# Two-layer graph attention on Trainium2: scores between the query/key pieces, attend ahead of the output product in the drain

## The chip, the cores and the metric

One core of a Trainium2 chip runs the whole program. The metric is device time in microseconds of one execution. TensorE (PE) multiplies, VectorE (DVE) and ScalarE (ACT) work on what it leaves in PSUM, GpSimd (POOL) works in SBUF, and SyncE (SP) issues the DMAs.

## The reference, cut to what matters

64 graphs of 128 nodes with 384 features pass through two attention layers of 12 heads (32 features each). `adj` masks and biases the first layer and biases the second.

```python
h = jnp.maximum(_layernorm(x, axis=-1), 0.0)
# layer 0
q, k, v = (split_heads(h @ W + b) for W, b in ...)
scores = einsum('bhqd,bhkd->bhqk', q, k) / sqrt(32) + beta * adj      # -9e15 where adj is 0
x = x + merge(einsum('bhqk,bhkd->bhqd', softmax(scores), v))
# layer 1, on the new x
h = jnp.maximum(_layernorm(x, axis=-1), 0.0)
scores = einsum('bqhd,bkhd->bhqk', h @ Wq.T, h @ Wk.T) * 384**-0.5 + 2 * adj
out = merge(einsum('bhqk,bkhd->bqhd', softmax(scores), h @ Wv.T + bv))
x = x + out @ Wo.T + bo
```

## The kernel before

The work is 128 passes, one for each graph in each layer; pass k belongs to layer 0 for k < 64 and to layer 1 above. Every engine runs its own `step(t)` for t up to 137, in an order that is written out by hand. In step t an engine works on several passes at once, each at its own distance: values and query/key of pass t, scores of t-4 (`SCORE`), the exponential of t-5 (`EXP`), the low halves of the probabilities of t-6 (`LOW`), attend of t-7 (`ATTEND`), normalising of t-8 (`LATE`), output product and y of t-9 (`OUT`), the store of t-10 (`STORE`). Steps 128 to 137 are the drain: there is no pass t any more.

Products are made in fp16 with a high and a low half of each operand, three matmuls for each (`split_product`, L978, matmuls at L984, a bias row at L981). Query and key of four graphs are made over four steps in two pieces each: `project(t, 0)` is 512 columns wide into `ps_qk`, `project(t, 1)` 256 wide into `ps_v`. ScalarE writes the high half of a piece (`qk_high`, L564 in layer 0), VectorE the low half (`qk_low`, L734), and `project_values(t + 1)` waits for the low half of the second piece, since both use `ps_v`. `project(t, 1)` itself waits for VectorE's low half of the values (`values_low`, L717).

`score` (L1046) fills `ps_s`; it waits until VectorE has taken the scores of the pass before. VectorE reduces each of the 12 heads with the bias and finds its maximum (`scores_and_tops`, L759), in two groups of six: `s_top_last` for heads 6 to 11, `s_top_first` for 0 to 5. GpSimd turns the maxima of the last six into `log_top` (L418) and subtracts them from the first six (`shift`, L411). ScalarE does the exponentials (L574, six of them; L581) and the high halves (`high_last` L589, `high_first` L595). GpSimd makes the low halves, `low_last` (L430) and `low_first` (L424), 128x768 each. SyncE transposes each half by DMA (`turn_probs`, L291) into one of two buffers of `probsT`, and `attend` (L1064) waits for both.

VectorE then takes the reciprocal of the sums (L787), normalises (L812 into `h_rows` for passes from 120, `DRAINED`), TensorE turns the rows (`turn_attn`, L975), ScalarE and VectorE write the halves of `attnT` (L604, `attn_low` L824), TensorE multiplies by the output weights (`project_out`) and VectorE adds the input rows (`finish`, L837, it sets `s_out`). `project_out(k)` in the drain waits for `finish(k - 1)`, since it writes the same bank. Once in four steps GpSimd also runs the `normaliser` (L395 to L404).

## Time and profile before

| | us |
|---|---|
| median of 3 runs | 984.78 |
| lowest, highest | 983.56, 985.2 |
| the profiled execution's own time | 979.73 |
| its span, first to last instruction | 978.0 |
| TensorE busy | 939.1 (96%) |
| VectorE busy | 854.2 (87%) |
| ScalarE busy | 864.1 (88%) |
| GpSimd busy | 877.9 (90%) |
| mean granted clock of TensorE, share of full | 0.992 |

All rows below are from the one profiled execution. Its time is 5.05 us below the median of the runs, so differences are read inside it and then put on the median. Matmuls overlap in the records, so the start of the next group, not the end of a row, tells how long one took. A row of the timeline gives start, length, engine, line, operation, what it writes and reads, and in brackets the idle time ahead of it with what ended it.

### The profile page before, as it was taken

Reading aid. Unit: us, or ns where it says so; the run is one execution under the profiler, and the core shown is the slowest. Engines: PE = TensorE matmul, PEld = TensorE weight load, DVE = VectorE, ACT = ScalarE, POOL = GpSimd, SP = SyncE. Lnnn points to the kernel's source line nnn. Section 1 sums busy time; section 2 is a strip of 40 time slices with the busy share of each in tenths; the row PEclk is TensorE's granted clock in tenths of the full one; section 3 lists DMA queues with packets and bytes.
Section 4 is the critical chain, followed back from the end, with each engine's and each line's share of the span. In section 5 each row is a group of like instructions: output and inputs, shape, how many; then the busy total and the mean of one; then the engine's idle time right before and its main releaser. Section 6 shows DMA issues by size and latency. Waiting matters only on the chain.

```text
span 978.0 us, 38582 instructions
## 1 busy us (share of the span) xinstructions
PE 939.1 (96%) x13732; PEld 622.4 (64%) x13732; DVE 854.2 (87%) x4438; ACT 864.1 (88%) x1865; POOL 877.9 (90%) x900
## 2 busy tenths in 40 slices
PE   6999999999999999999989999999999999999976
PEld 3566666666666666665656666666666666666653
DVE  6789999999989999989788999898989999988783
ACT  5799999999999999989888888888888888888781
POOL 4699999999999999999999999999999999998792
PEclk9999999999999999999999999999999999999998
DMA  9189999999999999998899999999999999989985
GB/s 290 66 160 174 200 183 192 191 198 190 189 197 185 184 202 187 190 192 163 167 192 181 183 183 185 191 184 184 196 182 188 189 183 187 184 160 161 159 163 120
DMA packets 504198, 177.43 MB, mean 181 GB/s; under 512 B 451908, under 2 KB 504008, under 8 KB 504008
## 3 DMA queue, kind: packets, MB, share of 16 engines
q1 hardware_dynamic: 504008, 174.98, 93.4%
q8 instruction: 109, 1.79, 0.8%
q14 instruction: 81, 0.66, 0.2%
HBM read 38.09 MB, written 25.17 MB: 65 GB/s over the span
## 4 chain that ended last, share of the span: by engine, by line
PE 72%; POOL 13%; DMA 5%; DVE 4%; issue 3%; ACT 2%; SPq 0%; DVEq 0%; POOLq 0%; ACTq 0%
PE ps_qk L984 28%; PE ps_v L984 24%; PE ps_o L1064 9%; PE ps_s L1046 6%; DMA probsT<-probs 4%; POOL probs L424 4%; POOL probs L430 4%; PE ps_turn L975 3%; POOL scores L411 3%; DVE scores L759 1%; POOL y L436 1%; POOL rstd L400 1%; PE ps_v L981 1%; DMA scores<-in_L_gnn_Wv_dram 1%; POOL log_top L418 1%
## 5 line engine op out<-in xcount | busy, mean ns | idle before, releaser
L759 DVE CUSTOM_DVE_ANT_0 scores<-ps_s,bias 128x128 f32<-128x128 f32 x1536 | 340.5, 284 | 0.1
L984 PE MATMUL ps_qk<-hT,w 128*128 128x512 f16 x1152 | 270.2, 380 | 0.0
L574 ACT ACTIVATE scores<-scores,log_top 128x128 f32<-128x128 f32 x768 | 237.4, 392 | 5.0 <-POOL log_top L418 4.3
L430 POOL TENSOR_TENSOR probs<-scores,probs 128x768 f16<-128x768 f32 x128 | 210.6, 1645 | 8.0 <-ACT probs L589 3.1
L424 POOL TENSOR_TENSOR probs<-scores,probs 128x768 f16<-128x768 f32 x128 | 212.1, 1657 | 5.1
L984 PE MATMUL ps_v<-w,hT 128*128 128x384 f16 x1152 | 211.0, 329 | 0.4 <-issue 0.4
L411 POOL TENSOR_TENSOR scores<-scores,top 128x768 f32<-128x768 f32 x128 | 188.1, 1470 | 8.4 <-DVE top L759 7.6
L984 PEld LDWEIGHTS ps_qk<-hT,w 128*128 128x128 f16 x1152 | 112.9, 98 | 123.2 <-issue 1.2
L984 PEld LDWEIGHTS ps_v<-w,hT 128*128 128x128 f16 x1152 | 113.5, 99 | 66.3 <-issue 3.3
L1064 PE MATMUL ps_o<-vals,probsT 128*128 128x33 f16 x4608 | 136.9, 178 | 10.4 <-DMA probsT<-probs 10.2
L1064 PEld LDWEIGHTS ps_o<-vals,probsT 128*128 128x128 f16 x4608 | 129.3, 96 | 22.1 <-DMA probsT<-probs 14.9
L984 PE MATMUL ps_v<-hT,w 128*128 128x256 f16 x1116 | 142.9, 273 | 0.0
L759 DVE DVE_READ_ACCUMULATOR2_ANT top<- 128x1 f32 x1536 | 127.5, 83 | 0.0
L984 PEld LDWEIGHTS ps_v<-hT,w 128*128 128x128 f16 x1116 | 102.3, 98 | 33.6 <-DVE vals L717 8.5
L581 ACT ACTIVATE scores<-scores,log_scale 128x768 f32<-128x768 f32 x128 | 118.9, 929 | 4.6 <-POOL scores L411 4.6
L589 ACT ACTIVATE probs<-scores 128x768 f16<-128x768 f32 x128 | 107.3, 838 | 4.0 <-DMA probsT<-probs 2.0
L984 PE MATMUL ps_qk<-w,attnT 128*128 128x384 f16 x576 | 107.3, 333 | 0.0
L595 ACT ACTIVATE probs<-scores 128x768 f16<-128x768 f32 x128 | 106.2, 830 | 0.0
L532 ACT ACTIVATE h_rows<-xin,neg_mean,rstd 128x384 f32<-128x384 f32 x128 | 89.1, 699 | 4.8 <-POOL neg_mean L375 4.1
L1046 PEld LDWEIGHTS ps_s<-qk 32*128 32x128 f16 x4608 | 65.4, 93 | 43.5 <-issue 43.4
L1046 PE MATMUL ps_s<-qk 32*128 32x128 f16 x4608 | 87.3, 215 | 3.2 <-DVE top L759 3.2
L975 PE MATMUL ps_turn<-ident,h_rows 128*128 128x128 f32 x384 | 66.5, 283 | 8.0 <-DVE h_rows L812 8.0
(82 smaller groups left out, 1348.7 us busy)
## 6 DMA issues: line engine op xcount, KB each, us to landing
xin<-in_x_dram SPq DMA_DIRECT2D x64, 192.0 KB, 3.4
x<-y SPq DMA_DIRECT2D x64, 192.0 KB, 3.6
xin<-x SPq DMA_DIRECT2D x64, 192.0 KB, 3.1
out_dram<-y SPq DMA_DIRECT2D x64, 192.0 KB, 3.7
adj_in<-in_adj_dram SPq DMA_DIRECT2D x32, 256.0 KB, 3.6
probsT<-probs SPq DMA_TRANSPOSE x256, 4.0
scores<-in_L_gnn_Wv_dram SPq DMA_DIRECT2D x2, 576.0 KB, 6.6
scores<-in_L_gnn_Wq_dram SPq DMA_DIRECT2D x2, 576.0 KB, 6.7
```

Source lines behind the costliest of these rows:

```text
L411: nc.gpsimd.tensor_tensor(t, t, top[:, k % (2 * RING), 0:SHIFTED].unsqueeze(2).to_broadcast([P, SHIFTED, P]), ALU.subtract).then_inc(s_shi ...
L424: nc.gpsimd.tensor_tensor(probs[:, k % 2, 1, 0:SHIFTED], scores[:, k % RING, 0:SHIFTED], probs[:, k % 2, 0, 0:SHIFTED], ALU.subtract).then ...
L430: nc.gpsimd.tensor_tensor(probs[:, k % 2, 1, SHIFTED:HEADS], scores[:, k % RING, SHIFTED:HEADS], probs[:, k % 2, 0, SHIFTED:HEADS], ALU.su ...
L574: ins = nc.scalar.activation(t, t, ACT.Exp, bias=log_top[:, k % RING, j:j + 1])
L581: nc.scalar.activation(t, t, ACT.Exp, bias=log_scale[:, 0:1]).then_inc(s_exp_first, 1)
L589: nc.scalar.activation(probs[:, k % 2, 0, SHIFTED:HEADS], scores[:, k % RING, SHIFTED:HEADS, :], ACT.Copy) \
L595: nc.scalar.activation(probs[:, k % 2, 0, 0:SHIFTED], scores[:, k % RING, 0:SHIFTED, :], ACT.Copy) \
L759: ins = nc.vector.tensor_tensor_reduce(scores[:, k % RING, h, :], ps_s[:, j, P * u:P * (u + 1)], bias[:, k // BG % 2, k % BG, :], SCALES[l ...
L975: ins = nc.tensor.transpose(dst[:, P * t:P * (t + 1)], rows[:, P * t:P * (t + 1)], ident[:, :])
L984: ins = nc.tensor.matmul(dst, stationary(a, t), moving(b, t), start=(row is None and t == 0 and n == 0), stop=(t == KT - 1 and n == 2))
L1046: ins = nc.tensor.matmul(ps_s[:, j, P * u:P * (u + 1)], qk16[rows, b, 0, a, u, tokens], qk16[rows, b, 1, c, u, tokens], start=(n == 0), st ...
L1064: ins = nc.tensor.matmul(ps_o[:, VW * h:VW * (h + 1)], probsT[:, k % 2, a, h, :], vals[:, k // BG % 2, k % BG, b, h, :], start=(m == 0), s ...
```

## The change

In layer 0 `score(t - SCORE)` now stands ahead of `project(t, 1)` on TensorE, as it did in layer 1 already. In the drain `attend` stands ahead of `project_out`, and `project_out` of a pass is called one step earlier from step 132 on (pass 123 and pass 124 both in step 132), so the last one stays in step 135. The first-half low products of passes 124 to 127 move from GpSimd to VectorE, behind that step's reductions, with a semaphore of their own (`s_lo_tail`) for which SyncE waits ahead of their transposes. From step 132 on VectorE's `finish` stands ahead of `attn_low`.

```diff
--- before.py
+++ after.py
@@ -36,6 +36,7 @@
 LOAD, STAT, ROOT, TURN, SPLIT = 11, 9, 6, 5, 4
 SCORE, EXP, LOW, ATTEND, LATE, OUT, STORE = 4, 5, 6, 7, 8, 9, 10
 DRAINED = PASSES - LATE
+LOWS_ON_VECTOR = PASSES - 4
 ON_VECTOR, ROWED_O = GRAPHS + 8, PASSES - 12
 W_Q, W_K, W_V, W_O = range(4)
 FETCHED = [2, 0, 1, 5, 3, 4, 6]
@@ -162,6 +163,7 @@
         s_hi_last = sem("s_hi_last")
         s_lo_first = sem("s_lo_first")
         s_lo_last = sem("s_lo_last")
+        s_lo_tail = sem("s_lo_tail")
         s_probsT = [sem("s_probsT0"), sem("s_probsT1")]
 
         s_o = sem("s_o")
@@ -280,7 +282,10 @@
 
             def turn_probs(k, part, first, last):
 
-                sp.wait_ge(first, k + 1)
+                if part == 1 and k >= LOWS_ON_VECTOR:
+                    sp.wait_ge(s_lo_tail, k + 1 - LOWS_ON_VECTOR)
+                else:
+                    sp.wait_ge(first, k + 1)
                 sp.nop(nofuse=True)
                 sp.wait_ge(last, k + 1)
                 sp.nop(nofuse=True)
@@ -501,7 +506,7 @@
                         low_last(t - LOW)
                     if exps and layer_of(t) == 1:
                         scaled_tops(t - EXP)
-                    if lows:
+                    if lows and t - LOW < LOWS_ON_VECTOR:
                         low_first(t - LOW)
                     if layer_of(t - LATE) == 0:
                         add_residual(t - LATE)
@@ -826,6 +831,12 @@
                     return
                 nc.vector.tensor_tensor(heads(attn16[:, k % 2, 1, :]), attn_of(k), heads(attn16[:, k % 2, 0, :]),
                                         ALU.subtract).then_inc(s_attn_lo, 1)
+
+            def low_first(k):
+
+                dve.wait_ge(s_hi_first, k + 1)
+                nc.vector.tensor_tensor(probs[:, k % 2, 1, 0:SHIFTED], scores[:, k % RING, 0:SHIFTED],
+                                        probs[:, k % 2, 0, 0:SHIFTED], ALU.subtract).then_inc(s_lo_tail, 1)
 
             def finish(k):
 
@@ -929,9 +940,13 @@
                         scores_free(k)
                         scores_and_tops(k, SHIFTED, HEADS, s_top_last)
                         scores_and_tops(k, 0, SHIFTED, s_top_first)
+                    if layer_of(t - LOW) is not None and t - LOW >= LOWS_ON_VECTOR:
+                        low_first(t - LOW)
+                    if layer_of(t - OUT) == 1 and not scored:
+                        finish(t - OUT)
                     if late == 1:
                         attn_low(t - LATE)
-                    if layer_of(t - OUT) == 1:
+                    if layer_of(t - OUT) == 1 and scored:
                         finish(t - OUT)
                 else:
                     if late is not None:
@@ -1118,14 +1133,12 @@
                 if layer_of(t) is not None:
                     project_values(t)
                     project(t, 0)
-                if scored and layer_of(t) != 0:
+                if scored:
                     score(t - SCORE)
                 for g in {2: (4, 5), 3: (6, 7)}.get(t, ()):
                     turn_rows(g)
                 if layer_of(t) is not None:
                     project(t, 1)
-                if scored and layer_of(t) == 0:
-                    score(t - SCORE)
                 if layer_of(t) is not None:
                     if layer_of(t - ATTEND) is not None:
                         attend(t - ATTEND)
@@ -1134,12 +1147,12 @@
                 else:
                     if layer_of(t - LATE) == 1:
                         turn_attn(t - LATE)
-                    if layer_of(t - OUT) == 1 and t - OUT != PASSES - 2:
-                        project_out(t - OUT)
-                    if t - ATTEND == PASSES - 1:
-                        project_out(PASSES - 2)
                     if layer_of(t - ATTEND) is not None:
                         attend(t - ATTEND)
+                    if layer_of(t - OUT) == 1 and t - SCORE <= PASSES:
+                        project_out(t - OUT)
+                    if layer_of(t - LATE) == 1 and t - SCORE >= PASSES:
+                        project_out(t - LATE)
                 for k in {0: (), 1: (), 2: (), 3: (8,)}.get(t, (t + TURN,)):
                     if layer_of(k) is not None:
                         turn_rows(k)
```

TensorE in the middle of layer 0, one step (`ps_v<-w,hT` is the value product, `ps_qk<-hT,w` and `ps_v<-hT,w` are the two pieces). Before:

```order
L984 MATMUL ps_v<-w,hT 128x384 x9
L984 MATMUL ps_qk<-hT,w 128x512 x9
L984 MATMUL ps_v<-hT,w 128x256 x9
L1046 MATMUL ps_s<-qk 128x128 x36
L1064 MATMUL ps_o<-vals,probsT 128x33 x36
L975 MATMUL ps_turn<-ident,h_rows 128x128 x3
```

and now, where the lines of the file lie 15 further down:

```order
L999 MATMUL ps_v<-w,hT 128x384 x9
L999 MATMUL ps_qk<-hT,w 128x512 x9
L1061 MATMUL ps_s<-qk 128x128 x36
L999 MATMUL ps_v<-hT,w 128x256 x9
L1079 MATMUL ps_o<-vals,probsT 128x33 x36
L990 MATMUL ps_turn<-ident,h_rows 128x128 x3
```

The 36 matmuls of the scores have gone ahead of the second piece; nothing else moved. In steps 4 to 6 the row of `ps_o` is absent.

TensorE at the end of the program, from the turn of step 134 on (`ps_turn` is `turn_attn`, `ps_o` attend, `ps_qk<-w,attnT` the output product with its bias row ahead). Before:

```order
L975 MATMUL ps_turn<-ident,h_rows 128x128 x3
L981 MATMUL ps_qk<-bias_rows,ones 128x384
L984 MATMUL ps_qk<-w,attnT 128x384 x9
L981 MATMUL ps_qk<-bias_rows,ones 128x384
L984 MATMUL ps_qk<-w,attnT 128x384 x9
L1064 MATMUL ps_o<-vals,probsT 128x33 x36
L975 MATMUL ps_turn<-ident,h_rows 128x128 x3
L981 MATMUL ps_qk<-bias_rows,ones 128x384
L984 MATMUL ps_qk<-w,attnT 128x384 x9
```

and now, from the same turn:

```order
L990 MATMUL ps_turn<-ident,h_rows 128x128 x3
L1079 MATMUL ps_o<-vals,probsT 128x33 x36
L996 MATMUL ps_qk<-bias_rows,ones 128x384
L999 MATMUL ps_qk<-w,attnT 128x384 x9
L990 MATMUL ps_turn<-ident,h_rows 128x128 x3
L996 MATMUL ps_qk<-bias_rows,ones 128x384
L999 MATMUL ps_qk<-w,attnT 128x384 x9
```

Before, the output products of 125 and 126 stand between the turn of 126 and the last attend. Now the attend follows the turn, 126's product stands behind it, and 125's has gone to step 133.

VectorE in step 133, the last one with a low product of the probabilities. Before (reciprocal, guard, normalise, `attn_low`, y):

```order
L787 RECIPROCAL recip<-ps_o 128x12
L790 SCALAR_TENSOR_TENSOR ps_o<-top,ps_o 128x12
L797 SCALAR_TENSOR_TENSOR recip<-ps_o,all_equal,recip 128x12
L812 TENSOR_TENSOR h_rows<-ps_o,recip 128x384
L824 TENSOR_TENSOR attnT<-ps_turn,attnT 128x384
L837 SCALAR_TENSOR_TENSOR y<-ps_qk,xin 128x384
```

and now:

```order
L792 RECIPROCAL recip<-ps_o 128x12
L795 SCALAR_TENSOR_TENSOR ps_o<-top,ps_o 128x12
L802 SCALAR_TENSOR_TENSOR recip<-ps_o,all_equal,recip 128x12
L817 TENSOR_TENSOR h_rows<-ps_o,recip 128x384
L838 TENSOR_TENSOR probs<-scores,probs 128x768
L848 SCALAR_TENSOR_TENSOR y<-ps_qk,xin 128x384
L829 TENSOR_TENSOR attnT<-ps_turn,attnT 128x384
```

The low product of the probabilities (`probs<-scores,probs`) is new behind the normalise, and y stands ahead of the low half of `attnT`.

## Rows read from the trace of the kernel before

**Rows 1.** Waits from 60 to 480 us: engine, line, releaser: total us, times, longest.

```profile
PEld ps_v L984 <- DVE vals L717: 7.1, 21, 0.5
PE ps_o L1064 <- DMA probsT<-probs: 5.0, 7, 2.0
```

**Rows 2.** Timeline of TensorE in step 4: start us, us, what.

```profile
39.48 1.15 PE L984 MATMUL ps_v<-hT,w 128*128 128x256 f16 x9
40.55 0.68 PE L1046 MATMUL ps_s<-qk 32*128 32x128 f16 x36
41.17 0.55 PE L975 MATMUL ps_turn<-ident,h_rows 128*128 128x128 f32 x3
41.71 0.34 PE L981 MATMUL ps_v<-bias_rows,ones 128*128 128x384 f16 x1
```

**Rows 3.** Timeline of ScalarE and VectorE in step 4, second piece.

```profile
40.66 0.47 ACT L564 ACTIVATE qk<-ps_v,qk_bias 128x256 f16<-128x256 f32 x1 [0.29 <-PE ps_v L984]
...
41.17 0.48 DVE L734 SCALAR_TENSOR_TENSOR qk<-ps_v,qk_bias,qk 128x256 f16<-128x256 f32 x1
```

**Rows 4.** Timeline of TensorE, first rows of steps 8, 9 and 61.

```profile
61.06 0.33 PE L981 MATMUL ps_v<-bias_rows,ones 128*128 128x384 f16 x1
...
67.60 0.33 PE L981 MATMUL ps_v<-bias_rows,ones 128*128 128x384 f16 x1
...
410.85 0.33 PE L981 MATMUL ps_v<-bias_rows,ones 128*128 128x384 f16 x1
```

**Rows 5.** Timeline of GpSimd in steps 46, 47 and 50.

```profile
312.56 1.65 POOL L430 TENSOR_TENSOR probs<-scores,probs 128x768 f16<-128x768 f32 x1
...
322.24 1.47 POOL L411 TENSOR_TENSOR scores<-scores,top 128x768 f32<-128x768 f32 x1
...
339.08 1.64 POOL L430 TENSOR_TENSOR probs<-scores,probs 128x768 f16<-128x768 f32 x1
```

**Rows 6.** Timeline of ScalarE and VectorE in steps 47 and 49.

```profile
323.74 0.94 ACT L581 ACTIVATE scores<-scores,log_scale 128x768 f32<-128x768 f32 x1 [0.28 <-POOL scores L411]
...
335.45 0.69 ACT L564 ACTIVATE qk<-ps_qk,qk_bias 128x512 f16<-128x512 f32 x1
...
337.30 0.28 DVE L759 CUSTOM_DVE_ANT_0 scores<-ps_s,bias 128x128 f32<-128x128 f32 x1
```

**Rows 7.** Timeline of TensorE in the drain.

```profile
938.83 1.07 PE L1064 MATMUL ps_o<-vals,probsT 128*128 128x33 f16 x36
...
965.86 0.32 PE L981 MATMUL ps_qk<-bias_rows,ones 128*128 128x384 f16 x1 [0.81 <-DVE y L837]
...
967.48 1.06 PE L1064 MATMUL ps_o<-vals,probsT 128*128 128x33 f16 x36
...
972.15 0.32 PE L981 MATMUL ps_qk<-bias_rows,ones 128*128 128x384 f16 x1 [1.73 <-DVE y L837]
```

**Rows 8.** Timeline of VectorE in the drain: y of passes 120 and 127.

```profile
939.58 0.55 DVE L837 SCALAR_TENSOR_TENSOR y<-ps_qk,xin 128x384 f32<-128x384 f32 x1
...
975.24 0.56 DVE L837 SCALAR_TENSOR_TENSOR y<-ps_qk,xin 128x384 f32<-128x384 f32 x1 [3.23 <-PE ps_qk L984]
```

**Rows 9.** Timeline of GpSimd and of SyncE's queue, pass 127's low half.

```profile
957.64 1.65 POOL L424 TENSOR_TENSOR probs<-scores,probs 128x768 f16<-128x768 f32 x1
...
960.42 2.32 SPq L291 DMA_TRANSPOSE probsT<-probs  x1
```

**Rows 10.** The page's DMA issues: count, median us from issue to landing.

```profile
probsT<-probs SPq DMA_TRANSPOSE x256, 4.0
```

**Rows 11.** Busy time by stage; behind the five engines the granted clock, DMA share, GB/s.

```profile
970.00:978.00 8.00, 3.40 (x13) 1.39 (x13) 1.58 (x3) 0.49 (x1) 0.00 (x0) 0.66 0.14 49
```

**Rows 12.** Timeline of GpSimd and VectorE at the start of layer 1.

```profile
436.60 1.65 POOL L424 TENSOR_TENSOR probs<-scores,probs 128x768 f16<-128x768 f32 x1
437.22 1.45 DVE L723 TENSOR_TENSOR vals<-vals 128x384 f16<-128x384 f32 x1
...
465.62 0.53 DVE L723 TENSOR_TENSOR vals<-vals 128x384 f16<-128x384 f32 x1
```

## The prediction

> **What bounds the kernel now.** I read the timeline of each engine by steps first, then the waits, then the end of the span. Pass k is one graph in one layer; step t is one round of every engine's loop. A first-layer step of TensorE holds the value product, piece one of query/key (512 columns), piece two (256), the scores, the attend of an older pass and a turn of rows. Undisturbed it takes 67.60 - 61.06 = 6.54 us [rows 4], so four steps take 26.16. The steps from 67.60 to 410.85 are 52, or 13 groups of four: 343.25 / 13 = 26.40 a group. TensorE is thus 0.24 a group above its own work, 3.1 us over the stretch. It shows 5.0 us of idle before attends that wait for the DMA of probsT, and weight loads of piece two held 7.1 us by VectorE's low half of the values (these overlap the matmuls before them) [rows 1]. In layer one each step of TensorE is full, and the change leaves those steps alone.
>
> A second ring goes almost as slowly as TensorE and does not contain it. GpSimd's low_last of step 46 starts at 312.56; its normaliser comes once in four steps, so the shift of step 47 starts at 322.24, ScalarE's exponential follows at 323.74, ScalarE runs without a pause to piece one of step 49 (335.45), VectorE begins the reductions at 337.30 and GpSimd is at low_last of step 50 at 339.08: 26.52 for four steps [rows 5, 6]. I call it the side ring. With the shortest normaliser stretch that I saw (9.50 in place of 9.68) it is 26.34. So the first layer is not held by TensorE's order alone.
>
> In the drain (the last ten steps, nothing left to project) no engine is full. Each pass goes transposes of probs, attend, normalise, turn, high, low, output product, y, one after the other, and the last attend starts at 967.48 [rows 7].
>
> **The change, part one: scores between the pieces.** No instruction is added. The scores move 1.07 us earlier (40.55 - 39.48) and piece two 0.61 later (41.17 - 40.55) [rows 2]. The scores wait for the reductions of the pass before, which stand ahead of the low half of the values on VectorE, so they meet no later wait than piece two met. What piece two feeds becomes 0.61 later. In step 4 there is no attend behind it: ScalarE starts 0.10 after it ends, VectorE 0.51 later, and the next value product 0.54 after that (41.71 - 41.17) [rows 2, 3]. That start moves from 41.71 to 40.09 + 1.08 + 0.10 + 0.51 + 0.54 = 42.32, a loss of 0.6. The same sum, with ScalarE's one step of work between its two halves, gives +1.0 at step 6, +1.1 at step 7 and, once the first attend (0.92) covers the chain, **+0.9 at step 8**.
>
> From there a new ring includes TensorE: piece two ends 5.26 into step 45; 0.10 and 0.51 to ScalarE and VectorE, 0.37 to the first reduction, 1.78 to GpSimd (339.08 - 337.30), 9.50 to the shift of step 47, 1.50 to ScalarE, 5.38 to piece one of step 48, 1.85 to the reductions (337.30 - 335.45) and 0.14 to step 49's start: 26.39, against 26.40 measured before [rows 4 to 6]. The 5.38 is 11.71 (323.74 to 335.45) less one step of ScalarE's work, 6.33, my estimate. So the holds by the values go, and a hold of about the same size comes in their place. The attend's wait for DMA is not cured: GpSimd's low half comes 0 to 0.5 later, and by the same addition a group with that wait lasts up to 26.69. Over 13 groups this is 0 to +3.8; I take +0.7, near the lower end, since before only 7 steps had the wait [rows 1]. **First layer: +1.6.** Its bounds: -3.1 + 0.9 = -2.2 (all of TensorE's holds vanish) and +4.7. The first steps of layer one are paced by GpSimd, so the shift is carried on, not absorbed.
>
> **Part two: low_first of passes 124 to 127 on VectorE.** Four products leave GpSimd (1.65 each [rows 9]), four come to VectorE. A product of 384 elements from SBUF takes 0.53 there [rows 12], and 384 elements more take 0.40 by my estimate (0.53 holds some fixed part, so twice 0.53 is its upper end), so 0.93 each. Their place counts more than their length: for 124 and 125 they stand behind twelve reductions, for 126 and 127 behind a normalise. The form of 384 took 1.45 at 437.22, when GpSimd had been in its own product since 436.60 [rows 12]: both inputs lay in SBUF and the two engines did not overlap. This agrees with the Trainium skill, SBUF — State Buffer, section Who interferes with whom, by which such a VectorE instruction and a GpSimd instruction that reads SBUF exclude each other for a whole instruction. By that rule three of the four could each lose up to 0.9, which is a rival below.
>
> **Part three: attend ahead of the output product.** In step 129 the attend starts at 938.83, when its DMA is in [rows 7]. Before, the output product ran in front of it, in that wait. Now it starts behind it, at 939.8, and ends at 941.4. VectorE's y (939.58 before [rows 8]) goes to 941.7, and the next pass's reciprocal stands behind it. I followed the queues from here: VectorE is 1.7 late in step 130, 1.9 in 131, 2.4 in 132 and 3.3 in 133. So low_first of 127 starts at about 961.7 and ends at 962.7, where GpSimd ended at 957.64 + 1.64 = 959.28 [rows 9]; its transpose is issued at 962.8 rather than 960.42 and lands some 4.1 later (4.0 is the median of all [rows 10]), at 966.9. The attend of 127 then starts at 966.9 instead of 967.48, since it no longer stands behind the output product of 126 (965.86 [rows 7]): **-0.6**.
>
> Behind it I take the tail as it was: 972.15 - 967.48 = 4.67 from the attend to the last output product, which waited at its end for y of 126 [rows 7]. That y now stands ahead of the low half, and 0.6 of the wait goes (0.56 for y, 0.05 for the signal); the output product of 126, now behind the attend, holds the turn 0.2. So the last product starts at 966.9 + 4.67 - 0.6 + 0.2 = 971.2. It took 975.24 - 972.15 = 3.09 to the last y [rows 7, 8], at a granted clock of 0.66 in this stage [rows 11], between 1.2 and 2.4 GHz, and after 1.73 of idle; the product of 126 took 967.48 - 965.86 = 1.62 at 2.4 GHz [rows 7], 1.9 up to its y. From the last y to the end of the span there are 978.0 - 975.24 = 2.76. The end is 977.0 with the slow product and 975.9 with the fast one, -1.0 or -2.1: **drain -1.6**, between them, since the idle before it is now about 1.2. Bounds: -3.5, if the attends in front draw all four passes forward by the 2 us between the landing of 127's transposes (964.8) and its attend; and +2.0 by a rival below.
>
> **Sum.** +1.6 - 1.6 = 0.0 on the profiled execution (979.73 with a span of 978.0). That execution is 5.05 below the median of the runs, 984.78; I put the change on the median: **984.8**.
>
> **Rivals.** (a) *Faster: both holds of TensorE go.* If ScalarE's slack absorbs the late piece two, the first layer runs at 26.16 a group: -3.1 + 0.9, with -2.1 in the drain: -4.3, or 980.5. For it: the waits in rows 1 are at just these places. Against it: the side ring of 26.34 has no TensorE in it. (b) *Slower: the second piece is late for the whole ring.* ScalarE, VectorE, GpSimd and the DMA each start 0.6 later in every step, the attends wait in each fourth step, 26.69 a group: +3.8 + 0.9 - 1.6 = +3.1, or 987.9. It decides from 26.55 a group on. For it: TensorE's idle before attends, 5.0 us in 7 steps [rows 1], shows that the low half is only just in time. Against it: a wait at one attend gives the next group its time back. (c) *Slower: the exclusion.* If each of the four products on VectorE takes 1.45 + 0.4 and holds GpSimd's shift as long, the drain is 0.9 x 4 = 3.6 worse: +1.6 - 1.6 + 3.6, or 988.4. For it the row at 437.22; against it, 127's stands where GpSimd has finished. (d) *The moves do nothing in the drain*, because the store or the DMA ends last anyway: then +1.6, inside the forecast.
>
> **Numbers.** About 0.2% (2.0 us) is what a measurement of this kernel can tell from no change. Forecast, with (d): 0.52, its own range 982.8 to 986.8. (a) 0.26, (b) 0.17, (c) 0.05. The range 980.8 to 987.8 leaves out half of (a) and most of (c), and the far side of (b). Faster 0.27, same 0.52, slower 0.21.
>
> **What would show it.** Right: in the first layer scores start 3.57 into a step and piece two 4.18; the value product of step 5 starts near 42.3 and step 8 near 62.0; a group of four takes 26.4 to 26.5; loads of piece two no longer wait for VectorE's values; y of 120 starts after 941 relative to a drain that begins as before; 127's low half ends later than GpSimd's did, yet its attend starts a little earlier; y stands ahead of attnT from step 132. Wrong: groups of 26.2, or above 26.6; an attend of 127 more than 2 us earlier; products on VectorE of 1.5 us and more.

## The result and the profile after

The change makes the kernel slower: 995.85 us (median of 4 runs, 993.41 to 997.34) against 984.17 (981.44 to 985.2) in the same comparison, a ratio of 1.0115 [1.0082, 1.0148]. The forecast was 984.8, its range ended at 987.8.

The page of the profiled execution of the change:

```profile
span 991.6 us, 38582 instructions
```

The span of before was 978.0, so the two profiles lie 13.6 apart (the medians 11.7). By stages, from the starts of TensorE's steps:

| stretch | before | after | difference | forecast |
|---|---|---|---|---|
| to the start of step 8 | 61.06 | 62.31 | +1.25 | +0.9 |
| steps 8 to 63 | 370.01 | 380.56 | +10.55 | +0.7 |
| steps 64 to 126 (layer one) | 488.91 | 489.99 | +1.1 | 0 |
| step 127 to the end | 58.02 | 58.74 | +0.7 | -1.6 |

TensorE in the first layer, the timeline of steps 8 to 11 and 61 (they answer to [rows 2, 4]):

```profile
62.31 0.32 PE L996 MATMUL ps_v<-bias_rows,ones 128*128 128x384 f16 x1
...
68.92 0.34 PE L996 MATMUL ps_v<-bias_rows,ones 128*128 128x384 f16 x1
...
72.60 0.68 PE L1061 MATMUL ps_s<-qk 32*128 32x128 f16 x36
73.21 1.16 PE L999 MATMUL ps_v<-hT,w 128*128 128x256 f16 x9
...
82.15 0.34 PE L996 MATMUL ps_v<-bias_rows,ones 128*128 128x384 f16 x1
...
422.82 0.33 PE L996 MATMUL ps_v<-bias_rows,ones 128*128 128x384 f16 x1
```

From 68.92 to 422.82 there are 13 groups of four steps: 27.22 a group, where 26.40 was measured before and 26.4 to 26.5 forecast. The scores start 3.68 into step 9 (72.60 - 68.92, forecast 3.57), piece two 4.29 (forecast 4.18).

ScalarE and VectorE in steps 9 and 10, the timeline (to [rows 3, 6]):

```profile
74.41 0.47 ACT L569 ACTIVATE qk<-ps_v,qk_bias 128x256 f16<-128x256 f32 x1 [0.17 <-PE ps_v L999]
...
80.17 0.68 ACT L569 ACTIVATE qk<-ps_qk,qk_bias 128x512 f16<-128x512 f32 x1
...
80.89 0.75 DVE L739 SCALAR_TENSOR_TENSOR qk<-ps_qk,qk_bias,qk 128x512 f16<-128x512 f32 x1 [0.29 <-ACT qk L569]
...
81.64 0.45 DVE L739 SCALAR_TENSOR_TENSOR qk<-ps_v,qk_bias,qk 128x256 f16<-128x256 f32 x1
```

This is a ring over two steps. ScalarE waits 0.17 for piece two of step 9, starts it at 74.41, and is then busy without a pause up to piece one of step 10 (80.17); VectorE follows 0.72 and 0.75 behind, and step 11 starts 0.51 after that, at 82.15: 13.23 for two steps, against 13.08 of TensorE's own work. In the steps in which GpSimd has the normaliser its shift holds ScalarE a little more: steps 11 and 12 take 6.82 and 6.70.

Waits from 60 to 480 us (to [rows 1]; columns: us in total, times, longest):

```profile
PEld ps_s L1061 <- issue: 19.0, 41, 1.2
...
PEld ps_o L1079 <- DMA probsT<-probs: 13.8, 16, 2.8
...
PE ps_o L1079 <- DMA probsT<-probs: 9.0, 9, 2.5
...
PEld ps_v L996 <- DVE qk L739: 2.2, 10, 0.2
```

The 7.1 us of weight loads behind VectorE's values are gone, as forecast. But TensorE waits for the landing of probsT (the moment when its DMA has written it) 9.0 us where it was 5.0; of the first layer alone (60 to 434 us) 6.5 in 8 waits, where it was 1.9 in 5. One of these, in step 36 (the low half's end on GpSimd, the transposes' issue, the attend):

```profile
250.24 1.66 POOL L429 TENSOR_TENSOR probs<-scores,probs 128x768 f16<-128x768 f32 x1
...
252.09 3.33 SPq L296 DMA_TRANSPOSE probsT<-probs  x2
...
257.72 1.07 PE L1079 MATMUL ps_o<-vals,probsT 128*128 128x33 f16 x36 [1.28 <-DMA probsT<-probs]
```

From the issue at 252.09 to the attend are 5.63 us; the median of before was 4.0 [rows 10].

TensorE in the drain (to [rows 7]); step 127 starts at 932.86 here and at 919.98 before:

```profile
951.70 1.21 PE L1079 MATMUL ps_o<-vals,probsT 128*128 128x33 f16 x36 [0.85 <-DMA probsT<-probs]
...
953.02 2.64 PE L999 MATMUL ps_qk<-w,attnT 128*128 128x384 f16 x9
...
964.98 1.16 PE L1079 MATMUL ps_o<-vals,probsT 128*128 128x33 f16 x36 [1.42 <-DMA probsT<-probs]
...
966.26 2.85 PE L999 MATMUL ps_qk<-w,attnT 128*128 128x384 f16 x9
...
972.56 3.09 PE L999 MATMUL ps_qk<-w,attnT 128*128 128x384 f16 x9
...
982.73 1.07 PE L1079 MATMUL ps_o<-vals,probsT 128*128 128x33 f16 x36 [0.47 <-DMA probsT<-probs]
...
987.12 1.63 PE L999 MATMUL ps_qk<-w,attnT 128*128 128x384 f16 x9
```

VectorE there (to [rows 8]), y of passes 120 and 123, and low_first of 127:

```profile
955.77 0.56 DVE L848 SCALAR_TENSOR_TENSOR y<-ps_qk,xin 128x384 f32<-128x384 f32 x1 [2.52 <-PE ps_qk L999]
...
975.76 0.56 DVE L848 SCALAR_TENSOR_TENSOR y<-ps_qk,xin 128x384 f32<-128x384 f32 x1 [3.97 <-PE ps_qk L999]
...
977.85 0.95 DVE L838 TENSOR_TENSOR probs<-scores,probs 128x768 f16<-128x768 f32 x1
```

and the granted clock of four stretches (the third column from the end):

```profile
966.30:969.00 2.70, 2.70 (x10) 1.17 (x8) 0.53 (x2) 2.70 (x8) 2.70 (x2) 0.55 0.73 174
972.60:975.50 2.90, 2.90 (x10) 1.18 (x8) 0.00 (x0) 0.92 (x2) 1.64 (x1) 0.50 0.89 168
...
980.40:981.80 1.40, 1.40 (x11) 0.86 (x10) 0.79 (x2) 0.00 (x0) 0.00 (x0) 1.00 1.22 215
...
976.00:991.60 15.60, 9.99 (x121) 6.68 (x121) 8.60 (x22) 1.48 (x3) 0.00 (x0) 1.00 0.39 102
```

Four output products run at 1.2 GHz, in 2.64 to 3.09 us, where nine of these matmuls take 1.63 at 2.4 GHz. Two of them stand behind an attend that waited for its DMA (953.02 and 966.26), the other two (945.40, which took 3.03, and 972.56) behind other waits of TensorE. VectorE stands for y 2.5 and 4.0 us, with the next normalise and low_first queued behind. The last attend starts 49.87 into the drain (982.73 - 932.86), before 47.50 (967.48 - 919.98): +2.4. Behind it 8.87 are left to the end of the span against 10.52, -1.65, with a granted clock of 1.00. The +2.4 is one profile against one: in the eleven profiles with the drain of before (before, e1, e4 to e7, e10 and e12 to e15) the last attend starts 47.1 to 50.4 into the drain, and the whole drain takes 56.5 to 61.0, so +2.4 and the +0.7 of the table lie inside what that drain does by itself. From the last attend to the end these eleven take 9.4 to 11.0; the 8.87 is below all of them.

### The profile page after: what moved, and what is told of

Its sections match the earlier page's. It is cut to its first block, busy times and chain, and to the rows that moved or that the text cites. A ratio compares the mean times of both kernels' runs of the same rounds, so it can differ in the third digit from the quotient of the medians.

```text
span 991.6 us, 38582 instructions
## 1 busy us (share of the span) xinstructions
PE 945.0 (95%) x13732; PEld 620.7 (63%) x13732; DVE 862.7 (87%) x4442; ACT 868.7 (88%) x1865; POOL 873.7 (88%) x896
## 4 chain that ended last, share of the span: by engine, by line
PE 57%; POOL 17%; DMA 9%; DVE 5%; ACT 5%; issue 5%; SPq 2%; DVEq 0%; POOLq 0%; ACTq 0%
PE ps_qk L999 23%; PE ps_v L999 19%; DMA probsT<-probs 8%; PE ps_o L1079 7%; POOL probs L435 5%; POOL probs L429 4%; PE ps_s L1061 4%; POOL scores L416 4%; PE ps_turn L990 2%; DVE scores L764 2%; ACT scores L579 2%; POOL y L441 1%; POOL rstd L405 1%; SPq L296 1%; ACT qk L569 1%
## 5 line engine op out<-in xcount | busy, mean ns | idle before, releaser
L435 POOL TENSOR_TENSOR probs<-scores,probs 128x768 f16<-128x768 f32 x128 | 210.7, 1646 | 11.1 <-ACT probs L594 5.3
L429 POOL TENSOR_TENSOR probs<-scores,probs 128x768 f16<-128x768 f32 x124 | 204.8, 1652 | 5.1
L1079 PEld LDWEIGHTS ps_o<-vals,probsT 128*128 128x128 f16 x4608 | 132.9, 96 | 25.8 <-DMA probsT<-probs 23.4
L999 PEld LDWEIGHTS ps_v<-hT,w 128*128 128x128 f16 x1116 | 99.1, 98 | 22.8
L999 PEld LDWEIGHTS ps_qk<-w,attnT 128*128 128x128 f16 x576 | 53.9, 100 | 33.2 <-issue 5.2
```

The lines of the kernel that those rows point to most:

```text
L429: nc.gpsimd.tensor_tensor(probs[:, k % 2, 1, 0:SHIFTED], scores[:, k % RING, 0:SHIFTED], probs[:, k % 2, 0, 0:SHIFTED], ALU.subtract).then ...
L435: nc.gpsimd.tensor_tensor(probs[:, k % 2, 1, SHIFTED:HEADS], scores[:, k % RING, SHIFTED:HEADS], probs[:, k % 2, 0, SHIFTED:HEADS], ALU.su ...
L999: ins = nc.tensor.matmul(dst, stationary(a, t), moving(b, t), start=(row is None and t == 0 and n == 0), stop=(t == KT - 1 and n == 2))
L1079: ins = nc.tensor.matmul(ps_o[:, VW * h:VW * (h + 1)], probsT[:, k % 2, a, h, :], vals[:, k // BG % 2, k % BG, b, h, :], start=(m == 0), s ...
```

## The experiments

**The parts apart.** e1 has the move in the first layer alone, e2 the drain alone (with low_first on VectorE).

```diff
-                if scored and layer_of(t) != 0:
+                if scored:
                     score(t - SCORE)
...
-                if scored and layer_of(t) == 0:
-                    score(t - SCORE)
```

> Only the first-layer move; the drain is that of the kernel before. Theory A (the ring through piece two: its end comes 0.71 later, and TensorE, ScalarE, VectorE and back to TensorE take 6.61 a step, 6.8 in the step with GpSimd's normaliser, with the waits of attends for their DMA on top): nearly the whole loss is here, 10 to 13 us over the kernel before, and groups of four steps of 26.7 to 27.3 in the first layer. Rival (the loss is an effect of the drain's changes or of the run as a whole): below 4 us.

> Only the changes of the drain; the first layer is that of the kernel before. Theory (attend in front makes VectorE wait for the output product at half clock in four steps, and gives part of it back behind the last attend): 0 to 2 us slower than before. The prediction's own walk: 1.0 to 2.1 us faster.

Measured: e1 995.3 us, ratio to before 1.0123 [1.01, 1.0146]; e2 982.59, 1.0004 [0.9991, 1.0016]. The whole loss is the first layer's, and the drain's three edits together change nothing that can be measured.

**Ring or landing.** e6 (scores between) and e7 (order of before) transpose 6 of the 12 heads of the probabilities, so nothing waits for the landing; e4 and e5 take part of ScalarE's load away (one exponential of a constant over six heads, where there were six of one head each; the maxima of these heads are left out).

```diff
 # e6, e7
-                sp.dma_start_transpose(probsT[:, k % 2, part], ...
+                n = HEADS // 2 if 2 <= k < GRAPHS else HEADS
+                sp.dma_start_transpose(probsT[:, k % 2, part, 0:n], ...
 # e4, e5
-                for j in range(HEADS - SHIFTED):
+                if layer_of(k) == 0:
+                    t = scores[:, k % RING, SHIFTED:HEADS, :]
+                    ins = nc.scalar.activation(t, t, ACT.Exp, bias=log_scale[:, 0:1], scale=0.0)
+                for j in range(HEADS - SHIFTED if layer_of(k) else 0):
```

> Scores between the pieces in the first layer, and ScalarE's six exponentials of a head each (1.85 us together) are one instruction over six heads (about 0.9) in that layer. It leaves out the maxima of heads 6 to 11 of layer 0 and replaces these exponentials by a constant. Theory A (ScalarE's step of work is a link of the ring): the ring loses 0.8 to 0.9 a step, so steps fall to TensorE's own 6.54 but for waits on DMA, groups of 26.2 to 26.4. Rival B (the ring is not it; transposes land too late): steps of 6.61 and attends' waits stay, groups of 26.7 and more.

> The kernel before with the same short exponential in layer 0 (the same work left out). The control: by theory A groups near 26.17, so the difference between the two orders falls below 2 us; by rival B the difference stays near 11 us.

> Scores between the pieces, and the transposes of probs of layer 0 from pass 2 on move 6 heads instead of 12, so the other heads' probsT stay as they were. Theory A: waits of attends vanish, but steps stay at 6.61 to 6.82, groups of 26.65 to 26.8, 5 to 6 us over its control. Rival B: groups fall to 26.2 to 26.4.

> The kernel before with the same half transposes in layer 0 (the same work left out). The control: attends no longer wait; groups of 26.2 to 26.35, held only by the side ring of GpSimd, ScalarE and VectorE.

Measured: e4 994.91 (1.0112 [1.0055, 1.017]), e5 980.99 (0.9975 [0.9945, 1.0005]), e6 988.46 (1.0034 [1.0005, 1.0062]), e7 979.63 (0.9966 [0.9942, 0.9989]). The timeline of e6, the starts of steps 9 and 61:

```profile
68.77 0.34 PE L982 MATMUL ps_v<-bias_rows,ones 128*128 128x384 f16 x1
...
416.12 0.34 PE L982 MATMUL ps_v<-bias_rows,ones 128*128 128x384 f16 x1
```

That is 26.72 a group with no landing wait at all; e7 has 26.33. The ring alone costs 0.39 a group. With the ring taken away (e4) plain steps fall to 6.54, yet the group stays at 27.06 (e5: 26.31), with 8.4 us of landing waits. The times say the same. e6 lies 0.7% over its control e7, 5.4 us in steps 8 to 63, as theory A had it. e4 lies 1.4% over its control e5, no less than e1 over before (1.2%): theory A's "below 2 us" failed there, since the landing waits took what the ring gave back. So neither cause alone is the loss. The balance of steps 8 to 63:

| kernel | order | steps 8 to 63, us | TensorE's landing waits | rest |
|---|---|---|---|---|
| before | before | 370.0 | 1.9 | 368.1 |
| e2, e3 | before | 369.7, 370.3 | 1.5, 2.1 | 368.2, 368.2 |
| e8, e9 | before | 371.2, 376.2 | 3.0, 7.0 | 368.2, 369.2 |
| e11 | before, later attend | 372.7 | 3.6 | 369.1 |
| e15 | before, high half later | 372.5 | 4.5 | 368.0 |
| e7 | before | 368.6 | 0 | 368.6 |
| e5 | before, no ring | 369.0 | 2.0 | 367.0 |
| after, e1 | between | 380.6, 380.9 | 6.5, 7.3 | 374.1, 373.6 |
| e6 | between | 374.0 | 0 | 374.0 |
| e10 | between, later attend | 376.5 | 3.3 | 373.2 |
| e4 | between, no ring | 379.0 | 8.4 | 370.6 |
| e12 | as e4, later attend | 372.4 | 3.8 | 368.6 |

The rest is 368 in the order of before and 374 with the scores between, +5.9; what is left of the +10.55 is in the waits, +4.6. The subtraction takes every microsecond of wait as lost, and e6 and e7, which have no waits, come out at the same 374.0 and 368.6. I put the +5.9 down to the ring. That is shown in part: with ScalarE's load taken away 3.6 of it stay (e4 against e5), and 1.6 with the later attend as well (e12 against e5, below).

**More time for the landing.** e10 is e1, and e12 is e4, with the first layer's attend behind the turn of rows, 0.37 us later in TensorE's order.

```diff
-                    if layer_of(t - ATTEND) is not None:
+                    if layer_of(t - ATTEND) is not None and layer_of(t) == 1:
                         attend(t - ATTEND)
...
                         turn_rows(k)
+                if layer_of(t) == 0 and layer_of(t - ATTEND) is not None:
+                    attend(t - ATTEND)
```

> e1_scores_between (995.3 us) with the first layer's attend issued behind the transposes of the output, instead of in front of them. Theory B: the high half's probabilities end 1.6 to 1.7 us into the next step in this order and TensorE waits for their landing; 0.37 us more of slack at each attend takes up to 0.37 us a step from these waits and leaves the ring through ScalarE at 6.6 us a step: a group of 26.75 to 27.05 in place of 27.24, 2.5 to 6 us less than e1 (989 to 993). Rival: the waits are moved to the normaliser or to the ring and nothing is won: 994 to 996.

> e4_between_short_exp (994.9 us, a group 27.06) with the attend of the first layer behind the transposes of the output: the maxima of heads 6 to 11 are left out in that layer and their exponentials are of a constant, so the ring through ScalarE is gone, and each attend has 0.37 us more before it waits for its probabilities. Theory (ring and landing waits together are the whole loss): the 8.4 us of TensorE's landing waits in 12 instructions fall to about 4, the group to 26.55 to 26.85, 988 to 992 us. Rival (a third cause holds the steps): 27.0 or more, 994 to 996.

Measured: e10 992.52, 1.0076 [1.0051, 1.0101], a group 26.91; e12 989.17, 1.0036 [1.0001, 1.007], a group 26.60. The waits of e10 from 60 to 434 us:

```profile
PE ps_o L1064 <- DMA probsT<-probs: 3.3, 5, 0.9
```

e1 had 7.3 in 10. With both causes weakened (e12) steps 8 to 63 are within 2.4 us of before, and 3.4 over e5, of which 1.8 is in landing waits; the 1.6 that are left have no place yet.

**Is it the late high half?** In the change ScalarE's high half ends 1.6 us into the next step, before 1.0 to 1.1 (medians). Three kernels in the order of before delay it on ScalarE alone: e13 puts the copy of turned rows ahead of it, e14 the normalising of rows, e15 the same in three of four steps.

```diff
 # e15; e14 without the two conditions on t % 4; e13 with rows_high(t + 1 + SPLIT)
-                if t >= RING and layer_of(t + TURN) is not None:
+                if t >= RING and layer_of(t + TURN) is not None and not (9 <= t <= 57 and t % 4 != 3):
                     normal_rows(t + TURN)
...
+                if 8 <= t <= 56 and t % 4 != 2:
+                    normal_rows(t + 1 + TURN)
                 if exps:
                     high_last(t - EXP)
```

> The kernel before with one change on ScalarE alone: in the steps of the first layer the copy of the turned rows (0.47 us) stands ahead of the two high halves of the probabilities instead of behind them, so the high half ends some 1.43 us into the next step (1.06 in the kernel before, 1.62 with the scores between the pieces) while TensorE's order and everything ahead of the exponentials stay. Theory (the late high half is what makes TensorE's attends wait for the landing): the landing waits of the first layer, 1.5 to 3.0 us in four executions of this order and 7.0 in a fifth, rise to 4 us or more, the group to 26.55 or more, 986 to 990 us. Rival (the landing waits come from what TensorE's own later places do, or the high half has room): waits stay at 1.5 to 3.0, the group at 26.35 to 26.5, within 1 us of the kernel before.

> The kernel before with one change on ScalarE alone: in the first layer the normalising of rows (0.70 us, it waits for nothing of TensorE's step) stands ahead of the two high halves of the probabilities, so the high half ends some 1.66 us into the next step, as in the change (1.62), and TensorE's order stays. e13_before_high_later could not tell this: there the moved copy had to wait for TensorE's turn (19.2 us in 42 waits of ScalarE), steps took 6.77 us, and the landing waits were 4.1 us. Theory (the late high half makes the attends wait): waits of 5 us or more from 60 to 434 us, group 26.6 or more, 986 to 990 us. Rival (it has room): waits 1.5 to 3.0, group 26.35 to 26.5, within 2 us of the kernel before.

> e14_before_rows_first without its side effect: there each fourth step waited on ScalarE for GpSimd's mean and root (20.1 us in 12 waits; steps of 7.8 us), while in the three others the high half ended 1.65 us into the next step, the steps stayed at 6.54 and TensorE waited only 1.1 us for landings. Here the rows stand ahead of the high halves in those three steps alone. Theory (the late high half makes the attends wait): landing waits of 4 us or more from 60 to 434 us, group 26.55 or more, 985 to 989 us. Rival (it has room): waits 1.5 to 3.0, group 26.35 to 26.5, within 2 us of the kernel before.

Measured: e13 997.2 (1.0121 [1.0022, 1.0219]), e14 996.63 (1.0124 [1.0095, 1.0152]), e15 984.93 (1.0005 [0.9977, 1.0033]). The first two miss their question: each made ScalarE wait. Their waits, of e13 and of e14:

```profile
ACT hT L538 <- PE ps_turn L977: 19.2, 42, 1.9
```

```profile
ACT h_rows L532 <- POOL neg_mean L404: 20.1, 12, 1.7
```

Such a pause of ScalarE comes out at TensorE: plain steps of 6.77 in e13, one of 7.8 in four in e14. In e15 ScalarE doesn't wait, the high half ends at 1.57 (median), and the time is that of before, as the rival had it, although the profile reaches what theory asked of it (group 26.57; 4.5 us of landing waits in 5 instructions, one of them 2.0). So a late high half in three steps of four costs nothing that the times show. But e15 leaves out the fourth step, and that is the one whose halves the attends of steps 36 and 52 read: there its high half ends at 0.97, as before.

TensorE waited in steps 36 and 52 in all five traces with scores between and full transposes, and in none of ten with the order of before. In step 36 of the change the high half that the attend reads was issued at 245.93, in the step before, and the low half at 252.09, 5.63 ahead of the attend; over the ten waits in these two steps it is 5.4 to 5.6. GpSimd's low half ends there only 0.2 later (0.90 into such a step, before 0.70; medians). So the wait is for the low half, and what is longer is its transfer. Two stretches of step 36, ahead of the gap in the transfer and in it (behind the five engines the granted clock, DMA share, GB/s):

```profile
253.50:255.70 2.20, 2.20 (x46) 1.28 (x45) 1.58 (x5) 2.20 (x8) 2.20 (x2) 1.00 1.16 205
256.10:257.20 1.10, 0.33 (x4) 0.05 (x1) 0.81 (x4) 1.04 (x3) 1.10 (x2) 1.00 0.05 5
```

Between them, at 255.70, a DMA of 16384 bytes of instructions starts, which the trace lists on a queue of its own; it takes 0.93. From 0.29 behind its start 23 packets of the transposes take 1.4 us each, where the mean is 0.02, and the attend starts 2.02 behind it. It is so in each of the ten waits: such a fetch 4.5 to 4.9 into the step, 15 to 23 packets that take over 0.9 us (up to 1.6), and the attend 1.9 to 2.1 behind the fetch. In the ten traces with the order of before the fetch of step 36 starts 5.5 to 6.4 into the step and no packet of that step's transposes takes so long; in step 52 it comes at 0.9 to 2.1. The largest waits of e9, e11 and e15 (1.53 to 1.95, all in step 25) have the same three things. So the new order has changed when instructions are fetched against the transposes. No run moves the fetch alone: that it holds the transposes up is argued from its coming together with the gap, not shown, and it is not known how much of the +4.6 is of this kind.

**The drain.** e3 keeps the order of before while scores are left and then has the attend in front; e8 has the attend in front throughout. Both leave low_first on GpSimd and the first layer as before. e9 is e3 with low_first of 124 to 127 on VectorE, e11 is e3 with the first layer's attend behind the turn.

```diff
 # e3 against before, TensorE
-                    if layer_of(t - OUT) == 1 and t - OUT != PASSES - 2:
+                    if layer_of(t - OUT) == 1 and t - SCORE <= PASSES:
                         project_out(t - OUT)
-                    if t - ATTEND == PASSES - 1:
-                        project_out(PASSES - 2)
                     if layer_of(t - ATTEND) is not None:
                         attend(t - ATTEND)
+                    if layer_of(t - LATE) == 1 and t - SCORE >= PASSES:
+                        project_out(t - LATE)
 # e8 against e3
-                    if layer_of(t - OUT) == 1 and t - SCORE <= PASSES:
-                        project_out(t - OUT)
                     if layer_of(t - ATTEND) is not None:
                         attend(t - ATTEND)
+                    if layer_of(t - OUT) == 1 and t - SCORE <= PASSES:
+                        project_out(t - OUT)
```

> Of the drain only what lies behind the last scores: the output products stand ahead of attend up to step 132, from then on a pass's own output product stands behind the next attend and y ahead of the low half; low products stay on GpSimd. First layer as before. Worked out from the trace of before: the attend of pass 127 starts when its DMA lands (964.85 instead of 967.48) and y of 126 no longer holds the last product: 3 to 4.5 us faster. Rival (the store, the clock or the DMA takes it back): within 1.5 us of before.

> The first layer's order as in the kernel before, TensorE's drain in the order of the change (attend in front from step 121 on), but the low products of steps 124 to 127 stay on GpSimd; it stands between e2_drain_only (982.6 us, low products on VectorE) and e3_late_drain (976.6, attend in front only where no scores are left). Theory: in the attend-first steps TensorE waits for the probabilities' landing while the short products around it run at the lower clock, so most of the 6 us between e2 and e3 is the order: 980 to 983 us. Rival: the order costs nothing and the low products on VectorE were the loss: 976 to 978 us.

> e3_late_drain with the low products of steps 124 to 127 on VectorE. Theory of the order: the low products themselves cost little, 0 to 2 us over e3: 976.5 to 978.5 us. Rival: a product of 0.95 us on VectorE locks GpSimd's shift (1.47 to 2.11 us in the trace of the change) and comes late on VectorE, which puts the last low half later: 979 to 983 us.

> e3_late_drain (976.6 us) with the first layer's attend behind the transposes of the output. Theory B: in the order of before the high half ends 0.6 us sooner, the waits that are left are 5 us in 7 instructions of 400 us, so up to 2.5 us are won: 974 to 976.5. Rival: the waits never decide in this order and the later attend costs nothing and wins nothing: 976.6 within 0.6.

| kernel | time, us | ratio to before | last attend into the drain | from there to the end |
|---|---|---|---|---|
| before | 982.03, 985.38 | 1 | 47.50 | 10.52 |
| e2 | 982.59 | 1.0004 [0.9991, 1.0016] | 50.42 | 8.94 |
| e8 | 982.84 | 0.9982 [0.9958, 1.0006] | 47.51 | 8.87 |
| e3 | 976.64 | 0.9941 [0.9927, 0.9954] | 45.75 | 9.36 |
| e9 | 982.89 | 0.9965 [0.9937, 0.9993] | 45.07 | 8.87 |
| e11 | 979.1 | 0.9936 [0.9913, 0.9959] | 44.62 | 11.58 |

(e2 and e3 come from one comparison, e8, e9 and e11 from another, in which before had 985.38 us in place of 982.03; the ratios compare.) TensorE in e3's drain, the timeline:

```profile
956.77 1.62 PE L986 MATMUL ps_qk<-w,attnT 128*128 128x384 f16 x9
...
962.00 1.17 PE L1066 MATMUL ps_o<-vals,probsT 128*128 128x33 f16 x36 [3.28 <-DMA probsT<-probs]
...
963.28 2.79 PE L986 MATMUL ps_qk<-w,attnT 128*128 128x384 f16 x9
...
966.24 1.06 PE L1066 MATMUL ps_o<-vals,probsT 128*128 128x33 f16 x36
```

While VectorE still has reductions, the product of e3 runs ahead of the attend; the one shown is at 2.4 GHz (1.62), and the y behind it is not late. Two of e3's output products are slow, one early in the drain (2.87) and one behind the last waits (2.79). e3 beats both kernels, by 0.6% against before, a little more than the 3 to 4.5 us that were expected. Its drain takes 55.1, and those of e11 and e9 56.2 and 53.9, below all eleven with the drain of before (56.5 to 61.0).

The order in the steps with scores is worth some 0.4% (e8 to e3, from two comparisons). Putting the low products on VectorE isn't settled: by the ratios e9 lies 0.24% over e3 and e2 0.22% over e8, the same way twice, but both inside the intervals. The last attend is 2.9 later in e2 than in e8 (50.42 and 47.51), where a y that is late holds VectorE ahead of low_first. In e9 no such loss shows: its profiled drain is the shortest of all (53.9 us), and its span of 981.8 has 5.6 us more in the first layer, whose order is e3's: 7.0 us of landing waits. e11 wins nothing over e3.

The exclusion shows in e9, GpSimd's and VectorE's timelines:

```profile
960.22 1.64 POOL L435 TENSOR_TENSOR probs<-scores,probs 128x768 f16<-128x768 f32 x1
```

```profile
960.93 1.74 DVE L838 TENSOR_TENSOR probs<-scores,probs 128x768 f16<-128x768 f32 x1
```

VectorE's product of 0.95 took 1.74: it ends 0.81 after GpSimd's. In the change it went the other way: two of GpSimd's shifts took 2.11 in place of 1.47 while VectorE was in its product, and none of VectorE's four was stretched. That agrees with the Trainium skill, SBUF — State Buffer, section Who interferes with whom.

## Why the prediction was wrong, step by step

- **The fill, +0.9**: measured +1.25. Right in kind; step 5 starts at 42.47 (forecast 42.3), step 8 at 62.31 (forecast 62.0). The 0.35 are within what one order does from one execution to another: step 8 starts at 60.4 to 61.6 with the order of before.
- **The new ring, 26.39 a group, no cost**: this step failed. The ring that I added went through GpSimd and took four steps. A shorter one decides: piece two, ScalarE's whole work of a step, piece one of the next, VectorE, the step after. With my own places it gives 5.36 + 5.76 + 1.85 + 0.14 = 13.11 for two steps, 26.22 a group, and 0.3 more in the normaliser's two steps, 26.52. The scores' late start of 0.11 in each turn of it makes 26.74; e6 measured 26.72. Against before's 26.33 without landing waits (e7) that is +0.39 a group, where I had 0. The sum was made after the result; e6 bears out its size, e4 and e12 only part of its cause.
- **The landing waits, +0.7, upper bound +3.8**: measured +4.6. I had taken GpSimd's low half as the one thing that is later, and a landing of its usual length. The low half is only 0.2 later; the transfers are longer, in steps 36 and 52 with a gap behind a fetch of instructions. The value near the lower end of the bounds rested on seven waits before; two of them, 3.1 of the 5.0 us, were in layer one, so the first layer had five. They were a sign that the low half had no room.
- **First layer, +1.6**: +11.8 (1.25 + 5.9 + 4.6).
- **Layer one, 0**: +1.1 in the profile. Kernels with this same layer one lie between 488.8 and 493.1, so it need not be the change's.
- **Attend of 127, -0.6**: +2.4. I had VectorE 1.7 to 3.3 late, from output products at 2.4 GHz (1.6 us). Four of them ran at 1.2 GHz, two behind an attend that had waited and two behind other waits, 2.64 to 3.09, so y of 120 came 22.91 into the drain (forecast 21.7), and low_first of 127 ended at 45.9 (forecast 42.7). The product at low clock stood in my working for the last pass alone. How much of the +2.4 that makes is open, since this attend moves by 3.3 from one profile of the old drain to another; e8, with the attend in front too and low_first on GpSimd, has it at 47.51.
- **The drain's sum, -1.0 or -2.1**: +0.7 in the profile, and nothing by e2's times. Of it the tail behind the last attend was right: -0.4 with a slow last product or -1.5 with a fast one (the rest of -1.0 and -2.1 is the -0.6 of the attend); it was fast, in 1.63, and the tail came to -1.65.
- **The exclusion, rival (c)**: real, and cheap: 0.64 twice, on GpSimd. **Rival (b)**, slower, had the right place. Its price of 26.69 took the landing waits alone and left the ring out; the two together gave 27.22. No rival came near the result: the slowest, (c), was priced at 988.4.

Groups above 26.6, which I had named as the sign of a wrong forecast, are what came.

The low clock is in the profile of the change: attends that wait 0.85 and 1.42 us, and a granted clock of 0.60 and 0.55 over the products behind them; ahead of the other two slow products (0.53 and 0.50) TensorE had stood still for 2.07 and 1.87 us. The Trainium skill, TensorE: Matmul & The Clock Gate, section HAM oscillation — how this bites in real kernels, has a loop whose compute is shorter than the wait for its data start each tile at the low clock. The trace agrees in that the low clock comes behind waits; the products here are longer than the waits ahead of them, and two products that stood 1.19 and 1.18 us (at 977.01 and 987.12) ran in 1.63 all the same.

## What to carry to other kernels

When a producer is moved later inside a step, look for the ring that runs through the fullest consumer, here ScalarE, busy 341.6 of 350 us from 60 to 410 before, and add it up with nothing else in it. Here pauses of 0.17 us of that engine went with plain steps of 6.61 us in place of 6.54. A wait for a transfer that shows only in a few steps is a sign that the slack is used up, so price a later producer at the far bound. In a drain, let a ready product run ahead of an instruction that waits for a transfer while other engines still have work for it (e3 against e8). And before a difference of 2 us between two profiles is explained, see how far the same code moves by itself: the drain of before took 56.5 to 61.0.

## What was not expected of the hardware

- A fetch of 16 KB of instructions and a gap of 1.4 us in the transposes of probs came together in each of the ten waits of steps 36 and 52 with scores between (205 GB/s ahead of the gap in the change, 5 in it).
- The same instructions in the same order had 1.5 to 7.0 us of landing waits in the first layer from one execution to another (e2, e9), and steps 8 to 63 took 369.7 and 376.2 us with them.
- Waits recur in the same steps of different kernels: 41 in all traces with full transposes but one (e4), and 36 and 52 with scores between.
- The matmuls of the scores (32 rows) start 0.11 later behind a full-array product than a full-array product had started there, with 19.0 us of weight loads that the trace puts down to issue in 41 places (16.0 in 63 before).
